# Softmax of a windowed attention: the product with the inverse sums goes to GpSimd, and VectorE's order within a unit changes

**Trace summary.** The page is one execution under the profiler, slowest core; times in us unless marked ns, Lnnn a source line. Parts: engine busy times, 40 slices in busy tenths (PEclk is TensorE's granted clock), DMA queues, the critical chain, the costliest instruction groups (busy, mean ns, idle before and its releaser), DMA issues.

```text
span 228.8 us, 10298 instructions
## 1 busy us (share of the span) xinstructions
PE 213.8 (93%) x4354; PEld 184.1 (80%) x4354; DVE 197.2 (86%) x403; ACT 158.6 (69%) x340; POOL 51.4 (22%) x94
## 2 busy tenths in 40 slices
PE   7599999889999999999989899999999999999883
PEld 7597985468889887788778688888888888888673
DVE  4798777689899998999996999899999989999960
ACT  2654047484667777777758588888888888888662
POOL 7892534102005103000202032005002200500241
PEclk9979999999999999999999999999999999999999
DMA  6910000000000001000010001000000100000011
GB/s 163 261 24 3 1 3 0 3 3 3 4 3 3 3 3 35 5 3 4 3 36 6 0 3 40 4 0 23 12 0 0 34 0 0 9 25 0 3 37 37
DMA packets 5376, 4.57 MB, mean 20 GB/s; under 512 B 1953, under 2 KB 5250, under 8 KB 5346
## 3 DMA queue, kind: packets, MB, share of 16 engines
q1 hardware_dynamic: 5120, 3.95, 7.0%
q10 hardware_dynamic: 226, 0.19, 0.4%
HBM read 2.56 MB, written 1.57 MB: 18 GB/s over the span
## 4 chain that ended last, share of the span: by engine, by line
PE 57%; DVE 27%; issue 7%; ACT 3%; DMA 2%; POOL 2%; DVEq 0%; POOLq 0%; ACTq 0%
PE banks L1007 8%; PE banks L992 7%; PE banks L1018 6%; PE banks L1035 6%; PE banks L973 6%; PE banks L984 6%; PE banks L1050 6%; PE banks L761 6%; DVE ssum L1447 4%; DVE smax L1450 4%; DVE score L1443 4%; DVE score L1457 3%; DVE score L1461 3%; DMA x_sb<-in_x 2%; PE banks L959 1%
## 5 line engine op out<-in xcount | busy, mean ns | idle before, releaser
L498 POOL TENSOR_TENSOR fin_img<-fin,x 96x96 f32<-96x96 f32 (+2 forms) x28 | 19.1, 713 | 113.0 <-ACT fin L681 113.0
L1443 DVE TENSOR_TENSOR score<-banks,bias 128x768 f32<-128x768 f32 x32 | 30.6, 956 | 8.7 <-PE banks L1007 8.3
L658 ACT ACTIVATE score<-score 128x768 f32<-128x768 f32 x32 | 26.8, 838 | 12.4 <-DVE score L1457 12.4
L664 ACT ACTIVATE prob_t<-banks 128x768 f32<-128x768 f32 x32 | 26.0, 811 | 10.4 <-PE banks L1018 10.1
L1461 DVE TENSOR_TENSOR score<-score,sinv 128x768 f32<-128x768 f32 x32 | 31.4, 981 | 0.0
L1050 PEld LDWEIGHTS banks<-o_sb,wout_sb 128*96 128x96 f32 x192 | 24.0, 163 | 8.1 <-issue 4.3
L1447 DVE TENSOR_REDUCE ssum<-score 128x12 f32<-128x768 f32 x32 | 30.2, 943 | 0.3 <-ACT score L658 0.3
L1457 DVE TENSOR_TENSOR score<-score,smax 128x768 f32<-128x768 f32 x32 | 30.4, 950 | 0.0
L1018 PE MATMUL banks<-ident,score 128*128 128x128 f32 x192 | 26.6, 275 | 3.9 <-DVE score L1461 3.7
L1450 DVE TENSOR_REDUCE smax<-score 128x12 f32<-128x768 f32 x32 | 30.2, 943 | 0.0
L992 PE MATMUL banks<-wqkv_sb,xn 128*128 128x384 f32 x64 | 29.2, 538 | 0.9 <-ACT q_sb L639 0.9
(11 more groups left out here) (158 smaller groups left out, 299.7 us busy)
## 6 DMA issues: line engine op xcount, KB each, us to landing
out<-fin_img SPq DMA_DIRECT2D x7, 192.0 KB, 2.1
x_sb<-in_x SPq DMA_DIRECT2D x3, 384.0 KB, 6.4
wqkv_sb<-in_L_conv_w_qkv SPq DMA_DIRECT2D x1, 432.0 KB, 7.1
x_sb<-in_x SPq DMA_DIRECT2D x2, 192.0 KB, 5.0
bias<-in_L_conv_pos_emb SPq DMA_DIRECT2D x16, 2.0 KB
w_sb<-in_L_conv_W ACTq DMA_DIRECT2D x1, 180.0 KB
wout_sb<-in_L_conv_w_out SPq DMA_DIRECT2D x1, 144.0 KB, 7.0
interp_sb<-in_interp SPq DMA_DIRECT2D x1, 128.0 KB, 6.4
```

What stands on the lines that cost most here:

```text
L1443: v.tensor_tensor(by_half(fresh), two[1][:, :, 0:HALF].rearrange("p i (a j) -> p i a j", j=WT), bc(bias[:, wn, :].unsqueeze(1).unsqueeze(1 ...
```

**Old kernel.**

- time, median of 3 runs: 230.85 us (230.78 to 231.95)
- the profiled execution's own time: 230.5 us
- span of its profile: 228.8 us
- busy: PE, DVE, ACT, POOL: 213.8, 197.2, 158.6, 51.4 us
- granted TensorE clock, mean: 0.993
- chain that ended last, by engine: PE 57%, DVE 27%, issue 7%, ACT 3%

**Computes.**

```python
x = x + _L0_conv_ref(_gn(x), ...)              # first layer: clusters, cosine weights, upsampling
# second layer: x = x + _L1_conv_ref(_gn(x), ...), where in _L1_conv_ref
xs = jnp.roll(x, shift=(-DISP, -DISP), axis=(2, 3))
q, k, v = map(to_windows, jnp.split(xs @ w_qkv, 3, axis=-1))
dots = jnp.einsum('bhwid,bhwjd->bhwij', q, k) * SCALE
dots = dots + pos_emb[REL[..., 0], REL[..., 1]]   # and the masks of the shifted windows
attn = jax.nn.softmax(dots, axis=-1)
out = jnp.einsum('bhwij,bhwjd->bhwid', attn, v)   # then windows back, @ w_out + b_out, roll back
```

**Patch.** From unit 4 on GpSimd multiplies the exponentials by the inverse sums, in its own queue between the unrolls. VectorE no longer does that product for these units, and its order within a step becomes sum and inverse of the old unit, then bias sum, maximum and subtraction of the new one. Units 0 to 3 keep the order of before and VectorE's product.

```diff
@@ -58,6 +58,9 @@
 HALF = HQ * 2 * WT
 ROWS = 2 * HQ * 2
 PAIR_PX = 2 * PX
+
+
+OWN_SCALES = 4
 
 
 LOADS = [(0, 4), (4, 6), (6, 8), (8, 12), (12, 16)]
@@ -499,11 +502,29 @@
                                         fin[:, :, r0:r0 + rn, c0:c0 + cn],
                                         old[:, :, r0:r0 + rn, c0:c0 + cn], ALU.add).then_inc(s_img, 1)
 
+            def scale_probs(t, w):
+
+                pool.wait_ge(s_iv, WINDOWS * t + w + 1)
+                g_.tensor_tensor(score[:, w, :, :], score[:, w, :, :], bc(sinv[:, w, :].unsqueeze(2), [128, ROWS, WT]),
+                                 ALU.mult).then_inc(s_pr, 1)
+
+            for n in range(OWN_SCALES, 7):
+                scale_probs(n // WINDOWS, n % WINDOWS)
             unroll(0)
+            for n in range(7, 11):
+                scale_probs(n // WINDOWS, n % WINDOWS)
             unroll(1)
+            scale_probs(2, 3)
             inverse_root(1, 2)
-            with pool.Fori(2, PAIRS - 1) as t:
+            for n in range(12, 15):
+                scale_probs(n // WINDOWS, n % WINDOWS)
+            with pool.Fori(2, PAIRS - 2) as t:
                 unroll(t)
+                scale_probs(t + 1, 3)
+                for w in range(WINDOWS - 1):
+                    scale_probs(t + 2, w)
+            unroll(PAIRS - 2)
+            scale_probs(PAIRS - 1, WINDOWS - 1)
 
             pool.wait_ge(s_out, 16 * (PAIRS - 1))
             for w in range(WINDOWS - 1):
@@ -1430,35 +1451,61 @@
             def by_half(ap):
                 return ap.rearrange("p (h a) j -> p h a j", h=2)
 
-            def soften(t, w, new, old, between=()):
-
+            def fresh_scores(g, w):
+
+                dve.wait_ge(s_sc, g + 1)
+                at_least(dve, s_tr, g - 3)
+                v.tensor_tensor(by_half(score[:, w, :, :]), two[1][:, :, 0:HALF].rearrange("p i (a j) -> p i a j", j=WT),
+                                bc(bias[:, w, :].unsqueeze(1).unsqueeze(1), halves), ALU.add).then_inc(s_bi, 1)
+
+            def maxima(g, w):
+                dve.wait_ge(s_bi, g + 1)
+                v.tensor_reduce(smax[:, w, :], score[:, w, :, :], AX.X, ALU.max).then_inc(s_mx, 1)
+
+            def shift_scores(g, w):
+                dve.wait_ge(s_mx, g + 1)
+                v.tensor_tensor(score[:, w, :, :], score[:, w, :, :], bc(smax[:, w, :].unsqueeze(2), wide1), ALU.subtract
+                                ).then_inc(s_sh, 1)
+
+            def sums(g, w):
+                dve.wait_ge(s_ex, g + 1)
+                v.tensor_reduce(ssum[:, w, :], score[:, w, :, :], AX.X, ALU.add).then_inc(s_sm, 1)
+
+            def inverses(g, w):
+                dve.wait_ge(s_sm, g + 1)
+                v.reciprocal(sinv[:, w, :], ssum[:, w, :]).then_inc(s_iv, 1)
+
+            def scale_probs(g, w):
+                dve.wait_ge(s_iv, g + 1)
+                v.tensor_tensor(score[:, w, :, :], score[:, w, :, :], bc(sinv[:, w, :].unsqueeze(2), wide1), ALU.mult
+                                ).then_inc(s_pr, 1)
+
+            def first_softmax():
+                fresh_scores(0, 0)
+                maxima(0, 0)
+                shift_scores(0, 0)
+
+            def soften_alone(go, between=()):
+
+                w, gn, wn = go % WINDOWS, go + 1, (go + 1) % WINDOWS
+                fresh_scores(gn, wn)
+                sums(go, w)
+                maxima(gn, wn)
+                run(between, 1)
+                inverses(go, w)
+                shift_scores(gn, wn)
+                scale_probs(go, w)
+
+            def soften(t, w, new=True):
 
                 tn, wn = (t, w + 1) if w + 1 < WINDOWS else (t + 1, 0)
                 gn, go = 4 * tn + wn, 4 * t + w
-                fresh, done = score[:, wn, :, :], score[:, w, :, :]
+                sums(go, w)
+                inverses(go, w)
                 if new:
-
-                    dve.wait_ge(s_sc, gn + 1)
-                    at_least(dve, s_tr, gn - 3)
-                    v.tensor_tensor(by_half(fresh), two[1][:, :, 0:HALF].rearrange("p i (a j) -> p i a j", j=WT),
-                                    bc(bias[:, wn, :].unsqueeze(1).unsqueeze(1), halves), ALU.add).then_inc(s_bi, 1)
-                if old:
-                    dve.wait_ge(s_ex, go + 1)
-                    v.tensor_reduce(ssum[:, w, :], done, AX.X, ALU.add).then_inc(s_sm, 1)
-                if new:
-                    dve.wait_ge(s_bi, gn + 1)
-                    v.tensor_reduce(smax[:, wn, :], fresh, AX.X, ALU.max).then_inc(s_mx, 1)
-                run(between, 1)
-                if old:
-                    dve.wait_ge(s_sm, go + 1)
-                    v.reciprocal(sinv[:, w, :], ssum[:, w, :]).then_inc(s_iv, 1)
-                if new:
-                    dve.wait_ge(s_mx, gn + 1)
-                    v.tensor_tensor(fresh, fresh, bc(smax[:, wn, :].unsqueeze(2), wide1), ALU.subtract
-                                    ).then_inc(s_sh, 1)
-                if old:
-                    dve.wait_ge(s_iv, go + 1)
-                    v.tensor_tensor(done, done, bc(sinv[:, w, :].unsqueeze(2), wide1), ALU.mult).then_inc(s_pr, 1)
+                    fresh_scores(gn, wn)
+                    maxima(gn, wn)
+                    shift_scores(gn, wn)
 
 
             for buf in (w1_sb[C:128, :], xp[C:128, :, :], xc[C:128, :, :]):
@@ -1512,7 +1559,7 @@
             residual_sum(0, 3)
 
             residual_stats(0, 2)
-            soften(-1, WINDOWS - 1, True, False)
+            first_softmax()
             residual_stats(0, 3)
             aggregate(1, 1)
 
@@ -1523,13 +1570,16 @@
                       5: (assignment,), 6: (move_up,), 7: (sums_first,), 8: (sums_middle,), 9: (sums_last,), 10: (last_center,),
                       11: (last_shifts,)}
             for n in range(LEAD * WINDOWS):
-                soften(n // WINDOWS, n % WINDOWS, True, True, (other_center,) if n == 0 else ())
+                if n < OWN_SCALES:
+                    soften_alone(n, (other_center,) if n == 0 else ())
+                else:
+                    soften(n // WINDOWS, n % WINDOWS)
                 run(second.get(n, ()), 1)
             with dve.Fori(LEAD, PAIRS - 1) as t:
                 for w in range(WINDOWS):
-                    soften(t, w, True, True)
+                    soften(t, w)
             for w in range(WINDOWS):
-                soften(PAIRS - 1, w, w + 1 < WINDOWS, True)
+                soften(PAIRS - 1, w, w + 1 < WINDOWS)
 
             dve.wait_ge(s_fin, WINDOWS * PAIRS)
             dve.wait_ge(s_out, 16 * (PAIRS - 1))
```

**Predicted.** The prediction took TensorE, at 5.05 us a unit, to bound the steady part and VectorE the early units. It summed 230.85 - 1.4 + 0.6 to about 230.1 us, put at 230.3 for the thin spare, range 228.3 to 234.0 us.

**Effect.** Slower: a run takes 0.74% more time than it did.

The changed kernel took 232.85 us (median of 11 runs, 232.49 to 233.41) against 231.03 us for the kernel before in the same comparison: ratio 1.0074, 95% interval 1.0053 to 1.0095. The medians exaggerate a little: most kernels here have runs at a mean granted TensorE clock of about 0.993 and others at 0.982 to 0.985, about 1 us slower, and 10 of the changed kernel's 11 runs were of the second kind, for a reason that no trace of it shows. The two profiled executions, both at 0.993, are 231.74 and 230.5 us, spans 230.0 and 228.8 us: 1.2 us apart, and that is the difference that the traces can explain.

A forecast was written before the change was run, and what follows sets the result against it.

The forecast's parts named there:

- early units: Eight units while the first layer's second half shares VectorE: 0.4 us gained in five, some loss in three, together -1.4 us.
- steady part: Some 19 units after the early units, paced by TensorE at 5.05 us a unit: should stay as it is.
- thin reserve: Steady part: the ring's spare 0.1 us under TensorE's step, so thin that the forecast was put at 230.3 us.
- last unit: End of the kernel: only here does GpSimd's longer product, an estimated 1.4 us, cost time, about +0.6 us.
- the ring: VectorE and ScalarE, sum to next sum: 0.87 + 4 x 0.99 + 0.13 = 4.96 us, barely under TensorE's 5.05 us.
- The rival that the prediction named: Steady part: GpSimd's long products overlap VectorE's subtractions, ring 0.2 us longer at 5.16 us, ending near 233.5 us; slower 0.35.

**Why the prediction was wrong.**

The forecast was 230.3 us, half a microsecond below the 230.85 of before: 1.4 us gained in the early units, nothing lost in the steady part but a thin reserve, 0.6 us lost in the last unit. The kernel became 0.74% slower (232.85 against 231.03 us). The range, 228.3 to 234.0 us, held the time; the forecast of a slight gain did not hold. Between the two profiled executions 1.2 us are explained below; the other 0.6 us between the medians are not. Times by stage are read from TensorE's turns, its transposes of the probabilities, one for each of the 32 units.

**The main cause.** The new order ties VectorE and ScalarE into a ring: sum, inverse, bias sum, maximum, subtraction, exponential, next sum. Undisturbed, the ring of the changed kernel comes round in about 5.02 us (GpSimd's products, each behind its inverse, started at 144.95, 149.97 and 154.99 us), just under TensorE's step of 5.05 us. Once in four units GpSimd's unroll runs beside the ring's subtraction, and the subtraction takes 1.19 to 1.29 us instead of 0.96. Before, the unroll stretched VectorE's work too (a subtraction from 0.94 to about 1.02 us, a product from 0.95 to 1.14), at no cost, as VectorE still waited 0.33 us for the next scores; the ring has no such wait. With the unrolls cut to a few elements, products and order unchanged, the subtraction took 0.96 to 0.99 us and the turns came 1.88 us sooner in all: 0.60 in the early units, 0.62 in the steady part, 0.66 at the end. That is more than the 1.2 us that the profiled executions before and after lie apart. The small unrolls also shorten GpSimd's queue, but in the changed kernel each product behind an unroll still waited 1.40 us or more for its inverse, so the queue held none of them up.

**Early units: right.** The prediction had a gain of 1.4 us, 0.4 us in each of five units and some loss in three, from a VectorE that sheds its product but no longer overlaps its steps. From the bias sum of unit 5 to that of unit 13 VectorE took 1.64 us less: five steps were 0.53 to 0.56 us shorter, three 0.24 to 0.47 us longer. The turns gained 1.75 us up to turn 12 and lost 0.34 in the next step, which is perhaps still the end of this stage. The gain takes both halves of the change: with the new order and the product on VectorE these units took 3.05 us more than before, and with GpSimd's product in the old order 0.26 us more, since there the product starts beside the subtraction, takes 2.11 us and holds back turns and output moves.

**Steady part: the failed step.** The prediction compared an estimated ring of 4.96 us with TensorE's 5.05 us and called the steady part unchanged; from turn 12 to turn 29 it lost 0.95 us. The estimate itself was near: with the products on VectorE behind the subtraction the ring ran at 5.00 us where it was read and cost nothing over 17 units (85.85 against 85.84 us). What failed is the step from there to no loss. The rival that the prediction named, a subtraction stretched by 0.2 us beside GpSimd, is what happened, but not beside the products: they lie beside bias sum and maximum, at an undisturbed 1.47 us. It was the unroll that stretched the subtraction, by 0.24 us in every fourth unit and not by 0.2 us in each. In the three units between, the ring makes up 0.03 us each, so the turn of every fourth unit came 0.13 to 0.17 us late, 0.61 us in all; with the small unrolls that went to nothing. The other 0.34 us are the one step from turn 12 to 13, which the small unrolls left as it was; its cause stays open.

**Last unit: the failed step with the larger price.** Only the longer product was counted, 0.6 us; the last two units lost 1.76 us. The order acts here too. The last bias sum, which started at 213.89 us as soon as its scores were there, now waited for sum and inverse of the unit before and started at 215.60, and TensorE, with no unit left to project, waited 1.47 us for the last product, where it had waited 0.58 us before. Putting that one step's order back gave 0.79 us of turns, and the time was not to be told from that of the kernel before (ratio 0.9993, 0.9966 to 1.002; span 229.3 us against 228.8); putting only the last product back to VectorE gave 0.49 us, about the 0.6 us that was forecast; the small unrolls gave 0.66 us. The three overlap and don't add: order and product put back together gave just 0.26 us, since then the last turn waits for GpSimd's queue: product of unit 30, unroll, output move, output projection.

The Trainium skill, in "SBUF — State Buffer", section "Who interferes with whom", says that a VectorE instruction with two SBUF inputs contends with a GpSimd instruction that reads SBUF, that one with at most one SBUF input, outside the 2-port modes, does not, and that issue order decides which of the two blocks. The traces agree: beside the bias sum, which has one input in PSUM, and the maximum the product took 1.47 us; begun 0.17 us behind a subtraction, which reads SBUF twice, it took 2.11 us, 0.64 us more where 0.77 us of the subtraction were left, and the subtraction kept its 0.94 us.

**What to carry to other kernels.**

Moving work to an idle engine shifts everything behind it in that engine's queue: look at what the displaced work will then run beside, and whether what it stretches still has a wait to lose. An order that shortens the busy time can tie two engines into a ring; compare the ring, with every wait in it, with the step of the engine that sets the pace, and count a spare of a few hundredths of a microsecond as none. At the end of a pipeline, where the pacing engine runs out of work, price the whole path of the last unit again.

**What the runs showed of the hardware.**

GpSimd's four unrolling adds took 1.68 to 1.80 us where VectorE ran no subtraction or product beside them, 2.40 to 3.15 us where it did, and 1.36 to 1.43 us when each wrote a single element a channel and image: most of their time is not in the elements. Each of the 28 products of 768 columns took 1.47 us to within 0.01 us in the changed kernel, and 2.11 us as the median of the same product in the old order.
